# Negated row maxima of the softmax: turned head by head and copied by ScalarE into the query slots

## The chip, the cores and the metric

The kernel runs on all 8 cores of one Trainium2 chip, one batch element on each core, with no exchange between cores. The time is device microseconds of the slowest core. A verdict of faster or slower stands for a difference of over 2%.

## The reference, cut to what matters

Each core computes one transformer layer, a residual with a layer norm, a quantised feed-forward product, and another residual with a layer norm, on 1024 tokens of 256 features. The part that the change touches is the causal attention of 16 heads of width 16:

```python
Q = jnp.einsum('bsd,dhr,hre->bhse', x, q_U, q_V) + q_b[None, :, None, :]
K = jnp.einsum('bhsr,hrd->bhsd', Pk, k_V) + k_b[None, :, None, :]
scores = jnp.einsum('bhse,bhte->bhst', Q, K) * scale
scores = jnp.where(causal[None, None], scores, -1000000000.0)
attn = jax.nn.softmax(scores, axis=-1)
ctx = jnp.einsum('bhst,bhtd->bhsd', attn, V)
```

Behind it stand the output projection, a layer norm, a feed-forward block with GELU, the residual sums, and the product with both operands rounded to 8-bit floats.

## The kernel before, in words

**Slots.** Queries and keys are split into three bf16 parts each, and the six products of parts that count are laid below each other, so a head takes 96 partitions of `slots` (`KS = 96`). Three more partitions (96 to 98, `KS` to `KM`) hold ones on the side of the keys and, on the side of the queries, three bf16 parts of the negated row maximum. One product over 99 partitions thus gives scores from which the row's maximum has been taken away, and ScalarE can apply the exponential straight from PSUM.

**Blocks.** Queries come in four chunks (0 to 511, 512 to 767, 768 to 895, 896 to 1023) and heads in four groups of four; a block is one chunk with one group, so there are 16, in the order chunk by chunk. For a block there are two passes. In the first, TensorE makes scores of 128 queries at a time (L934) and VectorE takes their maxima (L1147, L1150; L1158 joins two halves of the keys). GpSimd splits the negated maxima into three bf16 parts (L726 to L733, tile `m_part`). TensorE turns them, one transpose for each tile of 128 queries with all 4 heads in it (12 rows, L872, called by `max_rows`), ScalarE copies the 12 rows to `m_rows` (L773), and SyncE issues one transfer for each head that brings 3 rows to partitions 96 to 98 of that head's query slot (L644). In the second pass TensorE multiplies keys with queries (L955, and L958 for the mask on the diagonal), ScalarE takes exponentials into `probs` (L785), and TensorE multiplies with the values (L971). The first product of a block's second pass waits for `m_placed`.

**Order.** A planner (`schedule`) writes one order of steps for each engine from estimated durations and ranks; each engine then runs its list strictly in that order. The first pass of a block has the rank of a block that lies `MAX_LEAD` (3.012) earlier, so it runs about three blocks ahead of the second pass. Two banks of PSUM take the scores of the second pass (`S_RING = 2`), three those of the first (`A_RING = 3`), and two (`PX_BANKS`) everything else while attention lasts: `max_rows`, the turns of the block's result (`out_norm`), and the products of the layers behind. A step that wants a bank waits for the reader of the bank's last user (`free_bank`).

**SyncE.** All transfers go through SyncE's one queue. In its list stand, beside the transfers of maxima: `place` (L617, the split queries and keys to a scratch in DRAM), `fetch` (L631, from there to the slots; 6 transfers for each half of the tokens and each group of heads), the loads of the weights of the layers behind (L634 to L637), and the stores. The planner lets `fetch` of the second half come after the transfers of maxima of block 0 (groups 0 and 1) or block 1 (groups 2 and 3).

Of the kernel before, what the change touches and what calls it, by code (L numbers as in the profile page):

```python
# [21 lines left out]
P = 128  # L22
# [15 lines left out]
MROWS = 3  # L38
# [46 lines left out]
def halves(c):  # L85

    return tiles(c)[-1] // TH + 1
# [10 lines left out]


def max_units(c):  # L100

    return [(hh, i, part) for hh in range(HG) for i in tiles(c) for part in range(1 + (i >= TH))]
# [38 lines left out]
def schedule():  # L141
# [13 lines left out]
    def ps(ns):  # L155
        return ns / 2.4
# [10 lines left out]
    for hf in range(2):  # L167
# [5 lines left out]
        for f in range(2):  # L173
            for w in range(2):
                a, rank = (hf, f, w), RANK_QK[hf][f]
                step("qk", a, "pe", 1740, rank, [("fold_t.out", (w,)), ("x1_t.out", (hf, C - 1))], "px")
                step("qk.hi", a, "act", 600, rank, [("qk", a)] + [("written", (0, f))] * hf)
                k = len(pending["qk.hi"])
                step("qk.rest", a, "dve", 1100, rank, [("qk.hi", a)] + ([pending["qk.lo"][k - 3]] if k > 2 else []))
                step("qk.lo", a, "pool", 1200, rank, [("qk.rest", a)])  # L180
            step("place", (hf, f), "sp", 500, rank, [("qk.lo", (hf, f, 1))])
            info[("written", (hf, f))] = ("dma", DMA + 1400, 0, [("place", (hf, f))], None)
            for g in range(f * G // 2, (f + 1) * G // 2):
                step("fetch", (hf, g), "sp", 3300, rank + (8 if hf else 0), [("written", (hf, f))] + [("max_place", (g // 2,))] * hf)
                info[("placed", (hf, g))] = ("dma", DMA + 1200, 0, [("fetch", (hf, g))], None)
# [16 lines left out]
    for b, (c, g) in enumerate(BLOCKS):  # L202
# [8 lines left out]
        if halves(c) > 1:  # L211
            step("max_join", (b,), "dve", 250, early, [("max.out", (b, len(units) - 1))])
        step("max_parts", (b,), "pool", 1200, early,
             [("max_join", (b,)) if halves(c) > 1 else ("max.out", (b, len(units) - 1))] + [("max_rows", (b - 2,))] * (b > 1))
        step("max_rows", (b,), "pe", 60 * n, early, [("max_parts", (b,))], "px")
        step("max_rows.out", (b,), "act", 60 + 0.84 * w, early, [("max_rows", (b,))] + [("m_placed", (b - 2,))] * (b > 1))
        step("max_place", (b,), "sp", 1900, early, [("max_rows.out", (b,))])
        info[("m_placed", (b,))] = ("dma", DMA, 0, [("max_place", (b,))], None)
        at_once = heads_at_once(c)
        for j in range(key_steps(c)):  # L220
            lo, diag = diagonal(c, j)
            used = probs_used(b, j)
            for u in range(HG // at_once):
                a = (b, j, u)
                step("scores", a, "pe", ps(at_once * (w - lo + P * diag)), rank + RANK_SCORES, [("m_placed", (b,))], "scores")
                step("exp", a, "act", 60 + (0.84 * (w - lo) + 8) * at_once, rank, [("scores", a)] + ([("values", values[used - 1])] if used else []))
# [149 lines left out]
def build(nc, hidden, q_UT, k_UT, v_UT, qkv_V, out_UT, out_V, fc1_U, fc1_V, fc2_U, fc2_V, ffn_w, columns, rows,  # L376
# [12 lines left out]
    with ExitStack() as ctx:  # L389
# [21 lines left out]
        trash = sb("trash", [P, TRASH, HALF], BF16)  # L411
        m_rows = sb("m_rows", [MROWS * HG, 2, BANK], BF16)
        mx = sb("mx", [P, 2, TH, HG])
# [124 lines left out]
        mt_pe, mt_sb = sem("mt_pe"), sem("mt_sb")  # L538
        m_placed = [sem(f"m_placed{b}") for b in range(len(BLOCKS))]
        scores_pe, exp_done, pv_pe = sem("scores_pe"), sem("exp_done"), sem("pv_pe")  # L540
# [50 lines left out]
        def _(sp):  # L591
# [46 lines left out]

            def max_place(b):
                c, g = BLOCKS[b]  # L640
                q0, w = CHUNKS[c]
                sp.wait_ge(mt_sb, th("max_rows", b))
                for hh in range(HG):
                    sp.dma_start(queries(slice(KS, KM), g * HG + hh, q0, w), m_rows[MROWS * hh:MROWS * (hh + 1), b % 2, 0:w]).then_inc(m_placed[b], 16)  # L644

            def store(c):
# [4 lines left out]

            run(sp, {"place": place, "fetch": fetch, "max_place": max_place, "store": store})
            for c in range(NC):
# [3 lines left out]
        def _(pool):  # L657
# [57 lines left out]
            def max_parts(b):  # L715
# [8 lines left out]

                need(pool, mt_pe, b - 1)
                pool.tensor_scalar(part[:, :, :, 0], m, -1.0, None, ALU.mult).then_inc(neg_max, 1)  # L726
# [13 lines left out]
        def _(act):  # L740
# [26 lines left out]

            def max_rows(b):
                w = CHUNKS[BLOCKS[b][0]][1]
                need(act, mt_pe, th("max_rows", b))  # L770
                if b >= 2:
                    need(act, m_placed[b - 2], HG * 16)
                act.activation(m_rows[:, b % 2, 0:w], psum("max_rows", b)[0:MROWS * HG, :].bitcast(BF16)[:, 0:w], ACT.Copy).then_inc(mt_sb, 1)  # L773

# [77 lines left out]
        def _(pe):  # L852
# [83 lines left out]

            def max_rows(b):
                dst = free_bank("max_rows", b)[0:MROWS * HG, :].bitcast(BF16)
                need(pe, neg_max, (b + 1) * PARTS_STEPS)
                turn(dst, [m_part[:, b % 2, i, :, :].rearrange(flat) for i in range(len(tiles(BLOCKS[b][0])))], ident_b, mt_pe)  # L940

            def scores(b, j, u):
# [324 lines left out]
```

## Time and profile before

| | |
|---|---|
| three runs | 289.33, 291.94, 292.89 us; median 291.94 us |
| profiled execution | span 287.8 us (core 2, the slowest of 283.6 to 287.8 us) |
| own time of the profiled execution | the page gives its span alone; the median of the runs lies 4.1 us above it |
| busy, share of the span | PE 249.0 us (87%), DVE 177.4 (62%), ACT 141.7 (49%), POOL 78.4 (27%) |
| chain that ended last | PE 53%, DMA 19%, SyncE's queue 8%, DVE 8%, issue 6%, POOL 3%, ACT 1% |
| on that chain, transfers of maxima | 4% (slots<-m_rows), and 1% for issuing them (L644) |
| mean granted TensorE clock | 0.926 on core 2, 0.934 and 0.936 as medians of the two dies |

Busy time of PE counts each product from its start to its modelled end, and neighbours overlap, so 87% says little about how full the engine is; the gaps say more. [...]

### The profile page before, as it was taken

What the parts mean: (1) busy time and instruction counts of PE and PEld (TensorE: products, weight loads), DVE (VectorE), ACT (ScalarE), POOL (GpSimd) and SP (SyncE); (2) the same over time, 40 slices, a digit from 0 to 9 for tenths busy, and PEclk for the clock granted to TensorE, in tenths of its full rate; (3) what the DMA queues carried; (4) which work ended last, traced back from release to release, by engine and by line L of the source; (5) the groups of instructions that cost most, each with busy time, mean ns of one, the idle gap of its engine ahead of it and who ended that gap; (6) DMA issues with size and microseconds to landing.
All of it is one profiled execution on the core that took longest, in us unless ns stands there. A gap on an engine that the chain in (4) does not pass through costs nothing.

```text
span 287.8 us, 6463 instructions; the slowest of 8 cores (283.6 to 287.8 us)
## 1 busy us (share of the span) xinstructions
PE 249.0 (87%) x2283; PEld 148.1 (51%) x2283; DVE 177.4 (62%) x551; ACT 141.7 (49%) x296; POOL 78.4 (27%) x147
## 2 busy tenths in 40 slices
PE   7088990899892998799999999999899999999991
PEld 7054650546440543446654345357466665658981
DVE  3215990379771798468794327987948687422375
ACT  1033420010461665468376716867577677886411
POOL 3922611049630100101321002176201216100131
PEclk9659998599796899599999999999799999999999
DMA  4896385351352582000000000000100000010001
GB/s 95 181 211 148 109 163 136 116 187 53 91 153 99 138 199 72 2 1 3 2 2 1 1 3 0 2 1 3 54 24 1 0 4 2 4 39 3 2 0 36
DMA packets 15223, 16.85 MB, mean 59 GB/s; under 512 B 3704, under 2 KB 13400, under 8 KB 15192
## 3 DMA queue, kind: packets, MB, share of 16 engines
q1 hardware_dynamic: 15192, 16.45, 22.6%
q8 instruction: 18, 0.29, 0.4%
q14 instruction: 13, 0.11, 0.2%
HBM read 12.15 MB, written 4.19 MB: 57 GB/s over the span
## 4 chain that ended last, share of the span: by engine, by line
PE 53%; DMA 19%; SPq 8%; DVE 8%; issue 6%; POOL 3%; ACT 1%; POOLq 0%; DVEq 0%; ACTq 0%
PE bank L955 12%; PE bank L971 12%; PE bank L934 8%; DMA early_u<-v_UT 6%; DMA scratch<-early_p 5%; PE bank L1015 4%; SPq L631 4%; DMA slots<-m_rows 4%; PE bank L1021 4%; PE bank L872 4%; PE bank L989 4%; DMA slots<-scratch 3%; PE bank L958 2%; SPq L644 1%; DVE st L1092 1%
## 5 line engine op out<-in xcount | busy, mean ns | idle before, releaser
L785 ACT ACTIVATE probs<-bank 128x512 f32<-128x512 f32 (+3 forms) x172 | 85.5, 525 | 47.2 <-PE bank L958 35.7
L1150 DVE CUSTOM_DVE_ANT_0 trash<-bank,mask 128x128 bf16<-128x128 f32 (+3 forms) x128 | 59.0, 486 | 37.6 <-PE bank L934 37.4
L955 PE MATMUL bank<-slots 99*128 99x128 bf16 (+3 forms) x400 | 63.5, 253 | 9.6 <-DMA slots<-m_rows 9.5
L934 PE MATMUL bank<-slots 96*128 96x512 bf16 (+1 forms) x192 | 56.7, 347 | 10.5 <-DMA slots<-scratch 7.9
L955 PEld LDWEIGHTS bank<-slots 99*128 99x128 bf16 x400 | 31.1, 100 | 40.4 <-issue 19.9
L1147 DVE TENSOR_REDUCE mx<-bank 128x1 f32<-128x512 f32 x64 | 43.9, 687 | 10.2 <-PE bank L934 9.7
L971 PE MATMUL bank<-probs,vs 128*17 128x128 f32 (+3 forms) x800 | 48.8, 332 | 0.1
L934 PEld LDWEIGHTS bank<-slots 96*128 96x128 bf16 x192 | 18.5, 102 | 28.5 <-issue 12.8
L726 POOL TENSOR_SCALAR m_part<-mx 128x4 bf16<-128x4 f32 (+2 forms) x16 | 4.0, 253 | 94.9 <-DVE mx L1158 78.5
L958 PE MATMUL bank<-mask_t,ident_b 128*128 128x128 bf16 x128 | 25.0, 232 | 0.0
L856 PE MATMUL bank<-warm_zero 128*128 128x128 bf16 x295 | 22.6, 234 | 1.6 <-DVE bank L1048 1.6
L971 PEld LDWEIGHTS bank<-probs,vs 128*17 128x17 f32 x800 | 15.0, 97 | 15.6 <-issue 8.6
L856 PEld LDWEIGHTS bank<-warm_zero 128*128 128x128 bf16 x295 | 20.4, 106 | 2.2 <-DVE bank L1048 1.6
L686 POOL TENSOR_TENSOR rstd<-var_eps,half_neg 128x1 f32<-128x1 f32 (+2 forms) x14 | 11.2, 796 | 34.2 <-DVE var_eps L1104 33.9
L766 ACT ACTIVATE early_p<-bank,cols 128x512 bf16<-128x512 f32 x8 | 5.5, 687 | 28.3 <-PE bank L911 28.3
L1015 PE MATMUL bank<-early_p,w1v 128*128 128x128 f32 (+2 forms) x64 | 16.1, 386 | 0.1
L820 ACT ACTIVATE early_u<-bank,cols 128x128 f32<-128x128 f32 (+2 forms) x32 | 13.4, 480 | 5.5 <-PE bank L1015 5.5
L1021 PE MATMUL bank<-early_u,w2u 128*128 128x128 f32 (+2 forms) x64 | 15.2, 383 | 0.0
L958 PEld LDWEIGHTS bank<-mask_t,ident_b 128*128 128x128 bf16 x128 | 13.2, 103 | 3.1 <-issue 1.5
L695 POOL TENSOR_TENSOR early_p<-qk_rest,early_p 128x512 bf16<-128x512 f32 x8 | 9.4, 1170 | 19.5 <-DVE early_p L1126 19.4
L883 PE MATMUL bank<-early_u,v_blk 96*32 96x256 f32 x48 | 4.1, 472 | 8.9 <-DMA early_u<-q_UT 7.9
L1166 DVE RECIPROCAL rden<-bank 128x4 f32<-128x4 f32 (+2 forms) x16 | 3.3, 205 | 13.5 <-PE bank L872 13.4
(113 smaller groups left out, 324.6 us busy)
## 6 DMA issues: line engine op xcount, KB each, us to landing
scratch<-early_p SPq DMA_DIRECT2D x4, 768.0 KB, 6.6
slots<-scratch SPq DMA_DIRECT2D x16, 192.0 KB
slots<-scratch SPq DMA_DIRECT2D x16, 128.0 KB
x<-hidden SPq DMA_DIRECT2D x2, 512.0 KB, 9.8
slots<-scratch SPq DMA_DIRECT2D x16, 64.0 KB
early_u<-q_UT SPq DMA_DIRECT2D x1, 768.0 KB, 11.3
early_u<-k_UT SPq DMA_DIRECT2D x1, 768.0 KB, 13.0
early_u<-v_UT SPq DMA_DIRECT2D x1, 768.0 KB, 16.9
```

Of the source, the lines that this page charges most:

```text
L631: sp.dma_start(slots[DH * r0:DH * (r0 + n), w, hf, g * HG:(g + 1) * HG, :].rearrange("p h s -> p (h s)"), src).then_inc(placed[hf][g], 16)
L785: act.activation(p[:, u * at_once:(u + 1) * at_once, lo:w], ps[:, :, lo:w], ACT.Exp, scale=SCALE).then_inc(exp_done, 1)
L820: act.activation(hid(c)[:, f, :], psum("fc1_v", c, f)[:, 0:w], ACT.Gelu_apprx_tanh, bias=fc1b[:, f:f + 1]).then_inc(gelu_ok, 1)
L856: pe.matmul(bank[PO][:, 0:P], warm_zero[:, :], warm_zero[:, :], start=True, stop=True)
L934: pe.matmul(dst[:, 0:k1 - k0], queries(slice(0, KS), g * HG + hh, i * P, P), keys(slice(0, KS), g * HG + hh, k0, k1 - k0), start=True, sto ...
L955: last = pe.matmul(dst[:, k * w + lo:(k + 1) * w], keys(slice(0, KM), h, j * P, P), queries(slice(0, KM), h, q0 + lo, w - lo), start=True, ...
L958: last = pe.matmul(dst[:, k * w + lo:k * w + lo + P], ident_b[:, :], mask_t[:, :], start=False, stop=True)
L971: last = pe.matmul(bank[po][32 * hh:32 * hh + DH + 1, lo:w], vs[:, j, g * HG + hh, :], p[:, hh, lo:w], start=(j == 0), stop=(j == key_step ...
L1015: pe.matmul(dst[:, 0:w], w1v[:, f * P:(f + 1) * P], u_mem[:, place_of(c)], start=True, stop=True).then_inc(hid_pe, 1)
L1021: last = pe.matmul(dst[:, 0:CHUNKS[c][1]], w2u[:, f, :], hid(c)[:, f, :], start=(f == 0), stop=(f == F - 1))
L1147: dve.tensor_reduce(dst, a[:, :], AX.X, ALU.max).then_inc(row_max, 1)
L1150: dve.tensor_tensor_reduce(trash[:, k % TRASH, 0:w], a[:, 0:w], mask[:, HALF - w:HALF], 1.0, 3.0 * NEG, ALU.add, ALU.max, dst).then_inc(ro ...
```

## The change: what it does

The turn takes each head by itself: 3 rows out of a transpose, always at partitions 0 to 2 of the bank, with the tiles and heads of a bank side by side along its free dimension (up to 1024 bf16 in a bank, `heads_a_bank`). ScalarE copies them from there to partitions 96 to 98 of the query slots, for all heads of the bank in one instruction. In chunk 0 a block needs two banks and two copies (two heads each), in the other chunks one bank and one copy. The transfers, the tile `m_rows` and the semaphores `m_placed` are gone; the second pass waits for ScalarE's copy. The planner gets the new steps with their estimated durations, and `fetch` of the second half stands after the copy instead of the transfer.

```diff
+def heads_a_bank(c):
+    return min(HG, 2 * BANK // CHUNKS[c][1])
...
-                step("fetch", (hf, g), "sp", 3300, rank + (8 if hf else 0), [("written", (hf, f))] + [("max_place", (g // 2,))] * hf)
+                step("fetch", (hf, g), "sp", 3300, rank + (8 if hf else 0), [("written", (hf, f))] + [("max_rows.out", (g // 2, 1))] * hf)
...
-        step("max_rows", (b,), "pe", 60 * n, early, [("max_parts", (b,))], "px")
-        step("max_rows.out", (b,), "act", 60 + 0.84 * w, early, [("max_rows", (b,))] + [("m_placed", (b - 2,))] * (b > 1))
-        step("max_place", (b,), "sp", 1900, early, [("max_rows.out", (b,))])
-        info[("m_placed", (b,))] = ("dma", DMA, 0, [("max_place", (b,))], None)
+        per = heads_a_bank(c)
+        for u in range(HG // per):
+            step("max_rows", (b, u), "pe", 60 * n * per, early, [("max_parts", (b,))], "px")
+            step("max_rows.out", (b, u), "act", 220 + 0.84 * w * per, early, [("max_rows", (b, u))] )
...
-                step("scores", a, "pe", ..., [("m_placed", (b,))], "scores")
+                step("scores", a, "pe", ..., [("max_rows.out", (b, HG // per - 1))], "scores")
...
-            def max_place(b):
-                sp.wait_ge(mt_sb, th("max_rows", b))
-                for hh in range(HG):
-                    sp.dma_start(queries(slice(KS, KM), g * HG + hh, q0, w), m_rows[MROWS * hh:MROWS * (hh + 1), b % 2, 0:w]).then_inc(m_placed[b], 16)
...
-                act.activation(m_rows[:, b % 2, 0:w], psum("max_rows", b)[0:MROWS * HG, :].bitcast(BF16)[:, 0:w], ACT.Copy).then_inc(mt_sb, 1)
+                act.activation(slots[KS:KM, 0, q0 // HALF, h:h + per, q0 % HALF:q0 % HALF + w],
+                               psum("max_rows", b, u)[0:MROWS, :].bitcast(BF16)[:, 0:per * w].rearrange("p (h s) -> p h s", h=per),
+                               ACT.Copy).then_inc(mt_sb, 1)
...
-                turn(dst, [m_part[:, b % 2, i, :, :].rearrange(flat) for i in range(len(tiles(BLOCKS[b][0])))], ident_b, mt_pe)
+                turn(dst, [m_part[:, b % 2, i, hh, :] for hh in range(u * per, (u + 1) * per)
+                           for i in range(len(tiles(BLOCKS[b][0])))], ident_b, mt_pe)
...
-                    pe.wait_ge(m_placed[b], HG * 16)
+                    need(pe, mt_sb, th("max_rows", b, HG // heads_a_bank(c) - 1))
```

## Rows read from the trace of the kernel before

**Rows 1.** Waits: who waited for whom, total us, times, longest.

```profile
PE bank L955 <- DMA slots<-m_rows: 9.5, 3, 6.0
```

**Rows 2.** Timeline of PE: first product of the second pass, blocks 0 to 4.

```profile
74.39 0.38 PE L955 MATMUL bank<-slots 99*128 99x512 bf16 x1 [1.23 <-DMA slots<-m_rows]
...
91.77 0.58 PE L955 MATMUL bank<-slots 99*128 99x512 bf16 x1 [5.97 <-DMA slots<-m_rows]
...
103.70 0.39 PE L955 MATMUL bank<-slots 99*128 99x512 bf16 x1
...
116.70 0.59 PE L955 MATMUL bank<-slots 99*128 99x512 bf16 x1 [2.27 <-DMA slots<-m_rows]
...
129.21 0.39 PE L955 MATMUL bank<-slots 99*128 99x256 bf16 x2
```

**Rows 3.** Chain that ended last: the two longer transfers; start us, us, what.

```profile
83.73 7.90 DMA slots<-m_rows
...
111.93 4.63 DMA slots<-m_rows
```

**Rows 4.** Timeline of SyncE's queue: start us, us until the issue ended.

```profile
73.54 8.03 SPq L631 DMA_DIRECT2D slots<-scratch  x12
81.61 2.76 SPq L644 DMA_DIRECT2D slots<-m_rows  x4
...
92.91 6.95 SPq L631 DMA_DIRECT2D slots<-scratch  x12
...
101.36 8.31 SPq L637 DMA_DIRECT2D w2v<-fc_V  x1
```

**Rows 5.** Timeline of PE: the turn of block 0.

```profile
67.76 0.39 PE L872 MATMUL bank<-ident_b,m_part 128*12 128x128 bf16 x4
```

**Rows 6.** Tile m_part: its turns on PE; ns min/median/max.

```profile
L872 PE MATMUL bank<-ident_b,m_part x32: 216/219/222, 67.8 to 246.4; 128*12 128x128 bf16 x32
```

**Rows 7.** Lines by form, ACT: the copies of maxima; busy us, mean ns.

```profile
L773 ACT ACTIVATE m_rows<-bank 12x512 bf16<-12x512 bf16 x4 | 2.3, 587 | 7.4 <-PE bank L872 7.2
...
L773 ACT ACTIVATE m_rows<-bank 12x128 bf16<-12x128 bf16 x8 | 2.1, 259 | 3.0 <-PE bank L872 2.9
...
L773 ACT ACTIVATE m_rows<-bank 12x256 bf16<-12x256 bf16 x4 | 1.5, 369 | 0.6 <-PE bank L872 0.6
```

**Rows 8.** Windows: length, busy (count) of PE, PEld, DVE, ACT, POOL, PEclk, DMA, GB/s.

```profile
68.00:74.39 6.39, 5.08 (x50) 3.08 (x48) 6.25 (x30) 0.59 (x1) 5.73 (x12) 1.00 0.11 42
74.39:91.77 17.38, 11.41 (x84) 5.26 (x85) 9.67 (x40) 7.67 (x18) 5.16 (x11) 0.81 0.46 136
91.77:103.70 11.93, 11.79 (x91) 5.51 (x91) 8.48 (x31) 7.33 (x18) 1.13 (x5) 0.85 0.59 142
103.70:116.70 13.00, 10.53 (x90) 4.86 (x90) 10.13 (x34) 7.18 (x19) 1.06 (x5) 0.96 0.38 101
116.70:129.29 12.59, 12.55 (x87) 5.84 (x88) 7.71 (x25) 7.44 (x18) 1.05 (x5) 0.77 0.00 0
129.29:240.00 110.71, 107.83 (x1043) 61.31 (x1044) 78.32 (x223) 72.07 (x140) 27.93 (x57) 0.98 0.02 7
```

**Rows 9.** Waits of PE's weight loads, 91.77 to 129.29 us.

```profile
PEld bank L955 <- ACT probs L785: 7.3, 18, 0.9
```

**Rows 10.** The same view, 129.29 to 240 us.

```profile
PEld bank L955 <- ACT probs L785: 7.0, 21, 0.4
```

**Rows 11.** Waits of ACT, 91.77 to 129.29 us.

```profile
ACT probs L785 <- PE bank L958: 20.0, 18, 6.9
```

**Rows 12.** Windows: VectorE at its densest, and a stretch with turns.

```profile
100.00:112.00 12.00, 11.79 (x105) 5.52 (x104) 10.15 (x34) 7.81 (x21) 1.06 (x5) 1.00 0.65 161
...
124.00:137.00 13.00, 12.96 (x118) 7.01 (x117) 9.75 (x32) 9.89 (x24) 1.05 (x5) 1.00 0.01 2
```

**Rows 13.** Timeline of PE: turns within 124 to 137 us.

```profile
130.82 0.63 PE L872 MATMUL bank<-ident,o_sb 128*128 128x128 f32 x4
133.41 0.28 PE L872 MATMUL bank<-ident_b,m_part 128*12 128x128 bf16 x2
```

More of the change, by code:

```diff
@@ L213, in schedule @@
         step("max_parts", (b,), "pool", 1200, early,
-             [("max_join", (b,)) if halves(c) > 1 else ("max.out", (b, len(units) - 1))] + [("max_rows", (b - 2,))] * (b > 1))
-        step("max_rows", (b,), "pe", 60 * n, early, [("max_parts", (b,))], "px")
-        step("max_rows.out", (b,), "act", 60 + 0.84 * w, early, [("max_rows", (b,))] + [("m_placed", (b - 2,))] * (b > 1))
-        step("max_place", (b,), "sp", 1900, early, [("max_rows.out", (b,))])
-        info[("m_placed", (b,))] = ("dma", DMA, 0, [("max_place", (b,))], None)
+             [("max_join", (b,)) if halves(c) > 1 else ("max.out", (b, len(units) - 1))] + [("max_rows", (b - 2, HG // heads_a_bank(BLOCKS[b - 2][0]) - 1))] * (b > 1))
+        per = heads_a_bank(c)
+        for u in range(HG // per):
+            step("max_rows", (b, u), "pe", 60 * n * per, early, [("max_parts", (b,))], "px")
+            step("max_rows.out", (b, u), "act", 220 + 0.84 * w * per, early, [("max_rows", (b, u))] )
         at_once = heads_at_once(c)
@@ L224, in schedule @@
                 a = (b, j, u)
-                step("scores", a, "pe", ps(at_once * (w - lo + P * diag)), rank + RANK_SCORES, [("m_placed", (b,))], "scores")
+                step("scores", a, "pe", ps(at_once * (w - lo + P * diag)), rank + RANK_SCORES, [("max_rows.out", (b, HG // per - 1))], "scores")
                 step("exp", a, "act", 60 + (0.84 * (w - lo) + 8) * at_once, rank, [("scores", a)] + ([("values", values[used - 1])] if used else []))
@@ L411, in build @@
         trash = sb("trash", [P, TRASH, HALF], BF16)
-        m_rows = sb("m_rows", [MROWS * HG, 2, BANK], BF16)
         mx = sb("mx", [P, 2, TH, HG])
@@ L538, in build @@
         mt_pe, mt_sb = sem("mt_pe"), sem("mt_sb")
-        m_placed = [sem(f"m_placed{b}") for b in range(len(BLOCKS))]
         scores_pe, exp_done, pv_pe = sem("scores_pe"), sem("exp_done"), sem("pv_pe")
@@ L637, in fetch @@
                     sp.dma_start(w2v[:, :], fc2_V).then_inc(loaded["fc"], 16)
-            def max_place(b):
-                c, g = BLOCKS[b]
-                q0, w = CHUNKS[c]
-                sp.wait_ge(mt_sb, th("max_rows", b))
-                for hh in range(HG):
-                    sp.dma_start(queries(slice(KS, KM), g * HG + hh, q0, w), m_rows[MROWS * hh:MROWS * (hh + 1), b % 2, 0:w]).then_inc(m_placed[b], 16)
             def store(c):
@@ L650, in store @@
                              h_sb[:, tiles(c)[0]:tiles(c)[-1] + 1, :]).then_inc(stored[c], 16)
-            run(sp, {"place": place, "fetch": fetch, "max_place": max_place, "store": store})
+            run(sp, {"place": place, "fetch": fetch, "store": store})
             for c in range(NC):
@@ L723, in max_parts @@
                     need(pool, row_max, th("max", b, len(max_units(c)) - 1))
-                need(pool, mt_pe, b - 1)
+                if b > 1:
+                    need(pool, mt_pe, th("max_rows", b - 2, HG // heads_a_bank(BLOCKS[b - 2][0]) - 1))
                 pool.tensor_scalar(part[:, :, :, 0], m, -1.0, None, ALU.mult).then_inc(neg_max, 1)
@@ L766, in qk, with max_rows @@
                 act.activation(parts[:, f, w, 0, :], psum("qk", hf, f, w)[:, :], ACT.Identity, bias=(qb, kb)[w][:, f:f + 1]).then_inc(qk_hi, 1)
[L768 to L772, printed above, removed]
-                act.activation(m_rows[:, b % 2, 0:w], psum("max_rows", b)[0:MROWS * HG, :].bitcast(BF16)[:, 0:w], ACT.Copy).then_inc(mt_sb, 1)
+            def max_rows(b, u):
+                c, g = BLOCKS[b]
+                q0, w = CHUNKS[c]
+                per = heads_a_bank(c)
+                h = g * HG + u * per
+                need(act, mt_pe, th("max_rows", b, u))
+                act.activation(slots[KS:KM, 0, q0 // HALF, h:h + per, q0 % HALF:q0 % HALF + w],
+                               psum("max_rows", b, u)[0:MROWS, :].bitcast(BF16)[:, 0:per * w].rearrange("p (h s) -> p h s", h=per),
+                               ACT.Copy).then_inc(mt_sb, 1)
             def exp(b, j, u):
@@ L935, in row_scores, with max_rows @@
                           start=True, stop=True).then_inc(max_pe, 1)
-            def max_rows(b):
-                dst = free_bank("max_rows", b)[0:MROWS * HG, :].bitcast(BF16)
+            def max_rows(b, u):
+                per = heads_a_bank(BLOCKS[b][0])
+                dst = free_bank("max_rows", b, u)[0:MROWS, :].bitcast(BF16)
                 need(pe, neg_max, (b + 1) * PARTS_STEPS)
-                turn(dst, [m_part[:, b % 2, i, :, :].rearrange(flat) for i in range(len(tiles(BLOCKS[b][0])))], ident_b, mt_pe)
+                turn(dst, [m_part[:, b % 2, i, hh, :] for hh in range(u * per, (u + 1) * per)
+                           for i in range(len(tiles(BLOCKS[b][0])))], ident_b, mt_pe)
             def scores(b, j, u):
```

## The prediction

> **What bounds the kernel now.** I read the waits first, then the timeline around the ones that the change touches, then windows cut at the blocks. In the waits the reader is to see that PE stood three times, 9.5 us together, for transfers of maxima [rows 1], although there are 16 blocks: the first pass runs some three blocks ahead, and 13 times the transfer was long done. The timeline gives the places: the first products of blocks 0, 1 and 3 waited 1.23, 5.97 and 2.27 us [rows 2]. The chain says why: the last transfer of block 1 needed 7.90 us to land, that of block 3 4.63 us [rows 3], and both started late, because SyncE's queue held them back. Block 1's were issued at 81.61, right behind 12 fetches that took 8.03 us to issue, and block 3's stood behind one weight load whose issue took 8.31 us [rows 4]. So the stretch from 68 to 129 us is bounded by a queue, not by an engine; of its 61.3 us, VectorE is busy 42.2 and ScalarE 30.2 [rows 8]. After it, PE is busy 107.83 of 110.71 us [rows 8], and no transfer of maxima is waited for.
>
> **What goes away.** Four terms, all in that stretch.
>
> First, block 0's start. Its turn begins at 67.76 [rows 5]. Four turns take 0.39 us and one 0.22 [rows 5, 6], so the step from one to the next is (0.39 - 0.22) / 3 = 0.057 us. The first eight of the new sixteen end after 0.39 + 4 x 0.057 = 0.62 us, at 68.38. A copy of 1024 columns is not in the trace; 128, 256 and 512 columns take 259, 369 and 587 ns [rows 7], 0.85 ns for a column, so 587 + 512 x 0.85 gives 1.02 us. Two copies end near 70.5, where block 0 can begin instead of at 74.39: 3.9 us. The least is the wait itself, 1.23, should the work beside it set the pace; I take 3.9, as VectorE's and PE's lists have other work in between.
>
> Second and third, 5.97 us ahead of block 1 and 2.27 ahead of block 3 [rows 2]. What is late next in their place: VectorE's maxima. Block 1's maxima are ready before block 0's second pass ends, so the wait goes whole.
>
> Fourth, the clock. Blocks begin at 74.39, 91.77, 103.70, 116.70 and 129.21 [rows 2]. [...] Against block 2, the others lose 0.68 + 1.20 + 1.78 = 3.7 us. The ends are 0 and 3.7; I take 3.7, since block 2 is the nearest row for a block without a stall ahead.
>
> Together 3.9 + 6.0 + 2.3 + 3.7 = 15.9 us; the waits alone are 9.5.
>
> SyncE also loses 64 issues, and the second `place` moves ahead of transfers that it stood behind. I cost that at nothing: the fetches it releases are needed only by the maxima of blocks 6 and 7, and should they be late it is PE's list that stands (a rival below).
>
> **What is added.** TensorE turns 128 times instead of 32 (per block 16, 8, 4 and 4 in the four chunks instead of 4, 2, 1, 1). 96 more by 0.057 us are 5.5 us. The ends are 0, if they fill gaps in which PE waits for ScalarE anyway, and 96 x 0.22 = 21 if nothing overlapped; the rows show overlap, and PE has hardly a gap later, so I take 5.5.
> [...]
>
> ScalarE copies 3 partitions of 1024 columns where it copied 12 of fewer: chunk 0, 4 x (2 x 1.02 - 0.587) = 5.8 us; chunk 1, 4 x (1.02 - 0.369) = 2.6; chunks 2 and 3, 8 x (0.587 - 0.259) = 2.6. Together 11.0. Behind a copy in ScalarE's list stand exponentials, and PE waits for these with only two banks for scores. How much of 11.0 reaches the end is the open cost: nothing to all of it. Between 91.77 and 129.29 PE waited 7.3 us for exponentials [rows 9], a fifth of the time, and ScalarE waited 20.0 us for PE [rows 11]; after that 7.0 of 111 us [rows 10], a fifteenth. A piece put in makes such waits likelier, so I take a third of 5.8 and a tenth of 5.2: 2.5 us. Both ends stay in the range.
>
> In chunk 0 the two turns of a block take both banks of the ring that `out_norm` uses too, so PE may wait for a copy: 0 to 4 x 1.02 = 4.1 us. I take 0: the planner sees the bank and can put other steps first.
>
> VectorE has 42.2 us of work between 68 and 129.29 [rows 8], which would now have to fit in about 61.3 - 15.9 + 2.7 (half the turns) + 1.9 = 50 us, a busy share of 0.84. The densest stretch shows 10.15 of 12 us, 0.85 [rows 12]. It is just possible; I add 1.0 us, with ends 0 and what the second rival gives.
>
> **The sum.** -15.9 + 5.5 + 2.5 + 1.0 = -6.9 us. The profiled span of 287.8 becomes 280.9. The runs' median lies 4.1 us above that span, and that is not touched: 291.9 - 6.9 = 285.0 us, 2.4% faster. About 2% is what a measurement here tells from no change, which is 286.1 us.
>
> **The rivals.**
> VectorE takes over. If its share in the first chunk stays at the 0.75 that it has over blocks 1 to 3 without the 2.27 wait (26.3 of 35.3 us, [rows 2, 8]), the 42.2 us need 56.3 instead of 50; that costs 6.3 us in place of the 1.0 taken: 290 us. For it speaks that the first pass and the second share PE's list in fixed order; against it the 0.85 seen [rows 12]. Chance 0.18.
>
> A new wait in a new order. The planner writes another order from its estimates, and PE may meet a transfer again: the maxima of block 4 need the fetch issued from 73.54, of which the trace shows only that transfers issued behind it had landed by 83.73 + 7.90 = 91.6 [rows 3, 4]. These maxima run beside block 1, which now begins near 70.5 + 11.4 = 81.9. One wait of the size seen, 2.3 to 6.0 us [rows 2], gives 287 to 291. For it: that transfers land later than the planner expects is what caused all three waits. Chance 0.22.
>
> Slower: ScalarE's list becomes the turn of the two score banks. Each of the 20 copies then delays exponentials by its whole added length, 11.0 us, and only the bare waits come back: -9.5 + 5.5 + 11.0 = +7.0, 299 us. It decides from where nine tenths of the added copy time lie on the path (-9.5 + 5.5 + 11.0 x 0.89 = +5.8). Against it: ScalarE waited 20.0 us for PE where the copies are longest [rows 11]. Chance 0.07.
>
> The turns let the clock fall. If each of the four groups of 16 turns in chunk 0 cost what the fall ahead of block 3 cost, 1.8 us, that is 7.1: 292 us. Against it: 124 to 137 us holds at least six turns and a granted clock of 1.00 [rows 12, 13]. Chance 0.03.
> [...]
>
> The change doing nothing (the wait hidden anyway) is excluded for three blocks by the waits themselves and holds for the other 13.
>
> **The numbers.** The forecast has 0.50 and by itself reaches from 280 (no cost on ScalarE or VectorE, 291.9 - 15.9 + 5.5 = 281.5, and some turns in gaps of PE) to 288 (half of ScalarE's 11.0, 5.5 instead of 2.5). The first two rivals reach to 291, the last to 292, so 280 to 292 leaves out about 0.18: the slower case, and unforeseen gains. Faster by over 2% (under 286.1): most of the forecast, 0.40, and a little of the others, 0.06. Slower by over 2% (above 297.8): 0.07, and 0.02 for orders worse than one wait. The rest, 0.45, is within 2%.
>
> **What would show it.** Right: no wait of PE for a transfer at L955; block 0's first product near 70.5 and block 4's near 118; the copies near 1.02 us; the granted clock near 1 from 75 to 125 us; from block 4 on, distances a few us longer than before. Wrong: block 4 starting later than 122, with VectorE's share under 0.8 (first rival) or PE waiting at L934 for slots<-scratch (second); PE's waits for exponentials grown from 14 us by over 8 (third).

## The result, and the profile after

The changed kernel is slower: 306.74 us median (306.39 to 307.28) against 291.37 us (289.33 to 292.89), a ratio of 1.0555 with a 95% interval of 1.0502 to 1.0608. The profiled execution has a span of 304.7 us against 287.8, so 16.9 us were lost; the forecast had 6.9 won.

The transfers of maxima are gone as intended, and the wait of [rows 1] with them. The waits of the changed kernel show two others (who waited for whom: total us, times, longest):

```profile
ACT slots L772 <- PE bank L873: 26.0, 6, 18.7
...
PE bank L935 <- DMA slots<-scratch: 18.5, 2, 10.2
```

The first says that ScalarE's copy stood 18.7 us for a turn, the second that TensorE stood 10.2 us for a fetch. The timeline of TensorE in the changed kernel (start us, us, engine, line, operation, tiles, count, idle before) has the places of both:

```profile
67.07 0.61 PE L873 MATMUL bank<-ident_b,m_part 128*3 128x128 bf16 x8
...
84.53 2.34 PE L857 MATMUL bank<-warm_zero 128*128 128x128 bf16 x39
86.80 1.06 PE L873 MATMUL bank<-ident_b,m_part 128*3 128x128 bf16 x16
...
89.28 0.39 PE L959 MATMUL bank<-slots 99*128 99x512 bf16 x1
...
103.38 0.58 PE L935 MATMUL bank<-slots 96*128 96x512 bf16 x1 [10.23 <-DMA slots<-scratch]
```

The first half of block 0's turn runs at 67.07, as early as the turn of [rows 5]. The second half starts at 86.80, 19.7 us later, though its operand is the same tile. So block 0's first product stands at 89.28 and not at 74.39 [rows 2]. Just ahead of the late half TensorE only multiplies zeros, for 2.3 us (84.53 to 86.87) and at a granted clock of 1.00. Then 10.23 us go inside block 0's second pass, ahead of a product of the first pass (block 4's maxima), which waits for keys and queries of the second half of the tokens.

What the second half of the turn waited for is seen on VectorE, in its timeline in the changed kernel:

```profile
85.67 0.08 DVE L1154 DVE_READ_ACCUMULATOR2_ANT mx<- 128x1 f32 x1
85.67 0.74 DVE L1127 SCALAR_TENSOR_TENSOR qk_rest<-bank,cols,early_p 128x512 f32<-128x512 f32 x1
```

At 85.67 + 0.74 = 86.41 VectorE has read a bank of PSUM, 0.4 us before the turn. It is the last `qk.rest`: the second parts of the queries and keys of the second half of the tokens, step (1, 1, 1). What VectorE did before it is in a window of the changed kernel (columns as in [rows 8]):

```profile
66.40:85.67 19.27, 18.53 (x190) 11.74 (x188) 18.91 (x91) 1.01 (x1) 9.45 (x17) 1.00 0.06 22
```

It was busy 18.91 of 19.27 us, with maxima of the blocks behind block 0 (ScalarE, in the same stretch, 1.01 us). The product that this step reads had taken the second of the two `PX_BANKS` before block 0's turn. The ring gives its banks strictly in turn, so whoever comes second behind that product has to wait for VectorE.

SyncE's queue in the changed kernel (start us, us until the issue ended):

```profile
36.72 23.12 SPq L634 DMA_DIRECT2D slots<-scratch  x24
59.96 28.61 SPq L620 DMA_DIRECT2D scratch<-early_p  x2
88.62 21.84 SPq L634 DMA_DIRECT2D slots<-scratch  x24
```

The two `place` of the second half of the tokens hold the queue until 88.57: the second one needs the parts that come out of the same `qk.rest`. Behind them stand all 24 fetches of that half, the first of which were issued from 73.54 in [rows 4]. That is the 10.23 us.

The windows, cut at the first products of blocks 0 to 4, show where the time was lost (columns as in [rows 8]); first the changed kernel:

```profile
89.28:113.99 24.71, 13.60 (x103) 6.19 (x102) 4.86 (x16) 11.30 (x22) 1.28 (x6) 0.72 0.55 144
113.99:124.47 10.48, 10.05 (x92) 4.83 (x90) 8.07 (x26) 7.63 (x18) 1.05 (x5) 1.00 0.58 144
124.47:135.22 10.75, 10.44 (x93) 4.73 (x93) 8.22 (x28) 7.74 (x19) 1.04 (x5) 1.00 0.06 17
135.22:145.98 10.76, 10.45 (x93) 4.74 (x93) 8.23 (x28) 7.76 (x19) 1.04 (x5) 1.00 0.01 2
145.98:304.70 158.72, 148.99 (x1621) 91.80 (x1620) 94.14 (x269) 101.97 (x206) 36.30 (x70) 0.99 0.03 8
```

and the kernel before, from its block 4 on:

```profile
129.21:287.80 158.59, 148.92 (x1607) 92.51 (x1606) 99.63 (x291) 98.55 (x207) 38.36 (x75) 0.98 0.03 9
```

Block 4 starts 145.98 - 129.21 = 16.8 us later, and from there both kernels need the same 158.7 and 158.6 us. Of the 16.8, block 0's start is 89.28 - 74.39 = 14.9; the four blocks of chunk 0 last 56.7 us against 54.8, the other 1.9. Block 0 lasts 24.71 us against 17.38, while blocks 1 to 3 last 32.0 against 37.4, at a granted clock of 1.00. These three do not show what the added turns cost: their own turns all ran between 86.80 and 93.15, before and in block 0, and their maxima were done before block 0 began. So the loss lies at block 0's start and inside block 0, in one late bank and one late fetch.

### The profile page after: what moved, and what is told of

It reads as the page before. It is cut to its first block, busy times and chain, and to the rows that moved or that the text cites. A ratio compares the mean times of both kernels' runs of the same rounds, so it can differ in the third digit from the quotient of the medians.

```text
span 304.7 us, 6855 instructions; the slowest of 8 cores (297.4 to 304.7 us)
## 1 busy us (share of the span) xinstructions
PE 262.0 (86%) x2514; PEld 156.5 (51%) x2514; DVE 178.1 (58%) x551; ACT 152.1 (50%) x300; POOL 77.1 (25%) x147
## 4 chain that ended last, share of the span: by engine, by line
PE 63%; DMA 12%; DVE 8%; issue 6%; SPq 5%; ACT 3%; POOL 2%; POOLq 0%; DVEq 0%; ACTq 0%
PE bank L975 14%; PE bank L959 13%; PE bank L935 12%; DMA slots<-scratch 7%; DMA early_u<-v_UT 5%; PE bank L873 4%; PE bank L1019 4%; PE bank L993 3%; PE bank L1025 3%; SPq L634 3%; PE bank L857 2%; PE bank L962 2%; PE bank L912 2%; DVE trash L1154 1%; ACT probs L786 1%
## 5 line engine op out<-in xcount | busy, mean ns | idle before, releaser
L935 PE MATMUL bank<-slots 96*128 96x512 bf16 (+1 forms) x192 | 54.0, 337 | 22.0 <-DMA slots<-scratch 18.5
L959 PE MATMUL bank<-slots 99*128 99x128 bf16 (+3 forms) x400 | 60.9, 248 | 1.3 <-ACT probs L786 1.0
L975 PE MATMUL bank<-probs,vs 128*17 128x128 f32 (+3 forms) x800 | 49.7, 329 | 0.1
L959 PEld LDWEIGHTS bank<-slots 99*128 99x128 bf16 x400 | 30.2, 98 | 34.4 <-ACT probs L786 17.7
L935 PEld LDWEIGHTS bank<-slots 96*128 96x128 bf16 x192 | 17.8, 98 | 43.2 <-issue 22.1
L857 PE MATMUL bank<-warm_zero 128*128 128x128 bf16 x430 | 31.5, 224 | 1.6 <-DVE bank L1052 1.6
L772 ACT ACTIVATE slots<-bank 3x1024 bf16<-3x1024 bf16 (+1 forms) x20 | 16.4, 838 | 26.3 <-PE bank L873 26.0
L857 PEld LDWEIGHTS bank<-warm_zero 128*128 128x128 bf16 x430 | 27.8, 101 | 2.5 <-DVE bank L1052 1.6
L962 PE MATMUL bank<-mask_t,ident_b 128*128 128x128 bf16 x128 | 24.1, 225 | 0.0
```

The costliest lines, as they stand in the source:

```text
L772: act.activation(slots[KS:KM, 0, q0 // HALF, h:h + per, q0 % HALF:q0 % HALF + w], psum("max_rows", b, u)[0:MROWS, :].bitcast(BF16)[:, 0:pe ...
L857: pe.matmul(bank[PO][:, 0:P], warm_zero[:, :], warm_zero[:, :], start=True, stop=True)
L935: pe.matmul(dst[:, 0:k1 - k0], queries(slice(0, KS), g * HG + hh, i * P, P), keys(slice(0, KS), g * HG + hh, k0, k1 - k0), start=True, sto ...
L959: last = pe.matmul(dst[:, k * w + lo:(k + 1) * w], keys(slice(0, KM), h, j * P, P), queries(slice(0, KM), h, q0 + lo, w - lo), start=True, ...
L962: last = pe.matmul(dst[:, k * w + lo:k * w + lo + P], ident_b[:, :], mask_t[:, :], start=False, stop=True)
L975: last = pe.matmul(bank[po][32 * hh:32 * hh + DH + 1, lo:w], vs[:, j, g * HG + hh, :], p[:, hh, lo:w], start=(j == 0), stop=(j == key_step ...
```

## The experiments

Two theories. **Bank**: the second half of block 0's turn inherits a bank whose reader VectorE puts off, and SyncE's order follows from the same step; the turns and copies themselves cost little. **Work**: the added turns and longer copies set the time (by their length, the clock or the two banks for scores), and the late turn is a symptom of the planner's new order.

**e1, the late reader early.** The last `qk.rest` gets a rank ahead of the maxima, nothing else:

```diff
-                step("qk.rest", a, "dve", 1100, rank, [("qk.hi", a)] + ([pending["qk.lo"][k - 3]] if k > 2 else []))
+                step("qk.rest", a, "dve", 1100, -30 if a == (1, 1, 1) else rank, [("qk.hi", a)] + ([pending["qk.lo"][k - 3]] if k > 2 else []))
```

> The changed kernel with one rank of the planner altered: VectorE's step qk.rest (1, 1, 1), which reads the last product of queries and keys out of its PSUM bank, gets rank -30 instead of 48.354, so it runs ahead of the maxima of block 1 instead of behind those of block 3. Theory (bank): block 0's second turn waited 19 us only for that bank, and the fetches of the second half stood behind the same step. Then the second turn follows the first, block 0's first product comes near 72 to 75 us instead of 89.3, PE waits for no fetch at 103, block 4 begins near 118 instead of 146, and the time is 276 to 286 us. Rival (added work): the 96 turns and the longer copies (5.5 + 11 us) are themselves what the 15.4 us are lost to, and the late start only moves slack about; then the time stays at 300 us or more, with block distances over 12 us in chunk 0.

Measured: 282.77 us, a ratio to before of 0.9697 (0.9647 to 0.9748). Timeline of VectorE, then of TensorE, in e1:

```profile
67.04 0.75 DVE L1127 SCALAR_TENSOR_TENSOR qk_rest<-bank,cols,early_p 128x512 f32<-128x512 f32 x1
```

```profile
69.41 1.05 PE L873 MATMUL bank<-ident_b,m_part 128*3 128x128 bf16 x16 [0.32 <-POOL m_part L730]
...
72.61 0.38 PE L959 MATMUL bank<-slots 99*128 99x512 bf16 x1
```

The reader comes 18.6 us earlier, all sixteen turns of block 0 run in one go when GpSimd has the operand, and the second pass starts at 72.61. One rank takes 24.0 us out of the changed kernel. Windows of e1 at the blocks:

```profile
72.61:85.48 12.87, 11.73 (x100) 5.71 (x99) 10.69 (x50) 8.33 (x18) 7.91 (x18) 1.00 0.52 136
85.48:99.86 14.38, 13.63 (x127) 7.00 (x126) 12.12 (x46) 10.65 (x22) 1.48 (x7) 1.00 0.23 73
99.86:111.01 11.15, 10.57 (x95) 5.08 (x93) 9.17 (x31) 7.84 (x19) 1.05 (x5) 1.00 0.85 189
111.01:121.72 10.71, 10.52 (x95) 5.21 (x95) 8.34 (x30) 7.91 (x19) 1.04 (x5) 1.00 0.16 52
121.72:281.40 159.68, 150.31 (x1639) 93.04 (x1637) 98.31 (x286) 103.97 (x206) 37.10 (x75) 0.99 0.03 8
```

Within these blocks no product waits for a fetch. Block 4 begins at 121.72, later than the 118 expected and 24.3 us earlier than in the changed kernel.

**e2, one bank.** The two turns of a block of chunk 0 use one bank, the second after ScalarE's copy of the first; the rank of `qk.rest` stays late.

```diff
-            step("max_rows", (b, u), "pe", 60 * n * per, early, [("max_parts", (b,))], "px")
+            step("max_rows", (b, u), "pe", 60 * n * per, early, [("max_parts", (b,))] + [("max_rows.out", (b, u - 1))] * (u > 0), None if u else "px")
...
-                dst = free_bank("max_rows", b, u)[0:MROWS, :].bitcast(BF16)
+                dst = (psum("max_rows", b, 0) if u else free_bank("max_rows", b, 0))[0:MROWS, :].bitcast(BF16)
```

> The changed kernel, but the two turns of a block in chunk 0 use one bank of the ring, one after the other (the second waits for ScalarE's copy of the first), so the ring is used once for each block, as before the change. The same number of turns and copies. Theory (bank): the second turn of block 0 comes about 1.1 us behind the first, block 0's first product near 71 us, block 1's turn waits for qk.rest near 79 us as in the kernel before; 276 to 286 us. Rival (added work): 300 us or more.

Measured: 284.45 us, 0.9765 (0.97 to 0.9829). This is the cleanest proof, because the reader still comes behind both halves of the turn (at 74.97; the planner's new order has it sooner than the 85.67 of the changed kernel). Timeline of TensorE, then of VectorE, in e2:

```profile
68.21 0.61 PE L875 MATMUL bank<-ident_b,m_part 128*3 128x128 bf16 x8
...
70.11 0.61 PE L875 MATMUL bank<-ident_b,m_part 128*3 128x128 bf16 x8
```

```profile
74.97 0.75 DVE L1131 SCALAR_TENSOR_TENSOR qk_rest<-bank,cols,early_p 128x512 f32<-128x512 f32 x1
```

Both halves of block 0's turn are done before the last `qk.rest` runs, and the second pass starts at 71.96. The two halves stand 1.90 us apart, with the copy of 1.01 us between them (at 68.85). That is the wait that the prediction had priced, and it costs little.

**e3, SyncE's order alone.** In the changed kernel's list for SyncE the fetches of groups 0 and 1 stand ahead of the second `place`; TensorE's and VectorE's lists stay.

```diff
+            late = [("fetch", (1, 0)), ("fetch", (1, 1))]
+            mine = [e for e in ORDER if e[0] in ("place", "fetch", "store") and e not in late]
+            at = mine.index(("place", (1, 1)))
+            sp_order = mine[:at] + late + mine[at:]
...
```

> The changed kernel, with SyncE's list alone altered: the fetches of the second half for groups 0 and 1 stand ahead of the second write to the scratch, as in the kernel before. All other engines' lists are the same. Theory (bank): two losses come one after the other. Block 0's first product stays at 89.3 us (the bank), but the wait of 10.2 us for the fetch at 103.4 us goes; 296 to 299 us. If the fetch were the whole cause: 291 us or less. Rival (added work): the wait is slack and goes elsewhere; 303 to 307 us.

Measured: 298.03 us, 1.0241 (1.0173 to 1.031). SyncE's queue in e3:

```profile
72.71 7.44 SPq L634 DMA_DIRECT2D slots<-scratch  x12
88.10 0.38 SPq L620 DMA_DIRECT2D scratch<-early_p  x1
92.22 6.92 SPq L634 DMA_DIRECT2D slots<-scratch  x12
```

The fetches go out at 72.71 and from block 0's start on no product waits for one any more, but block 0 still starts at 89.18. So of the 24.0 us that e1 took out, 8.7 (306.74 - 298.03) belong to the order on SyncE and the remaining 15.3 to the bank and what else the rank moves.

**e4, the late bank in the kernel before.** The kernel before, transfers and all, with chunk 0's turn split in two turns of two tiles, each with a bank and a copy of its own (`turns` is 2 in chunk 0, otherwise 1).

```diff
-        step("max_rows", (b,), "pe", 60 * n, early, [("max_parts", (b,))], "px")
+        k = turns(c)
+        for u in range(k):
+            step("max_rows", (b, u), "pe", 60 * n // k, early, [("max_parts", (b,))], "px")
...
```

> The kernel before, transfers kept, with the turn of each block in chunk 0 split into two turns of two tiles each in two banks of the ring, copied by two instructions of 256 columns. No turn is added (32), and ScalarE gains only 4 x 0.15 us. Theory (bank): two banks a block are enough to be late: block 0's second turn waits for the bank of the last product of queries and keys, and block 0's first product comes at 85 us or later; 298 to 312 us. Rival (added work): nothing of note is added, so 289 to 293 us as before.

Measured: 303.13 us, 1.0395 (1.0337 to 1.0453). Timeline of TensorE in e4, the two halves:

```profile
66.78 0.28 PE L880 MATMUL bank<-ident_b,m_part 128*12 128x128 bf16 x2
...
86.50 0.39 PE L880 MATMUL bank<-ident_b,m_part 128*12 128x128 bf16 x4
```

The same gap of 19.7 us, with no more turns than before and no copy to the slots, and block 0 starts at 91.84. The second bank, with the order that the planner then writes, makes the old kernel 4% slower. Part of the loss is again late fetches, as in the changed kernel: TensorE waits for them 4.42 us at 103.74 and 5.25 us at 130.37.

**e5, the early reader in the kernel before.** The rank of e1 in the kernel before, so that the change can be judged against an equal.

```diff
-                step("qk.rest", a, "dve", 1100, rank, [("qk.hi", a)] + ([pending["qk.lo"][k - 3]] if k > 2 else []))
+                step("qk.rest", a, "dve", 1100, -30 if a == (1, 1, 1) else rank, [("qk.hi", a)] + ([pending["qk.lo"][k - 3]] if k > 2 else []))
```

> The kernel before, with the same one rank altered as in the run with the early reader (qk.rest (1, 1, 1) at -30). It tells how much of that run's 282.8 us belongs to the change. Theory (the change is worth its two waits, the bank hides it): block 1's turn comes earlier, near 74 instead of 79.7 us, so its transfers are issued ahead of or among the fetches and the 5.97 us wait shrinks, but block 3's transfers still stand behind the weight loads; 285 to 291 us, and the change then brings 1 to 3%. Rival (the rank alone is the gain): 283 us or less, the change itself worth nothing.

Measured: 289.68 us, 0.9942 (0.9912 to 0.9973). Timeline of TensorE in e5:

```profile
78.02 0.39 PE L872 MATMUL bank<-ident_b,m_part 128*12 128x128 bf16 x4
92.82 0.59 PE L955 MATMUL bank<-slots 99*128 99x512 bf16 x1 [7.01 <-DMA slots<-m_rows]
```

The waits for transfers of maxima stay (9.9 us in all, against 9.5). Block 1's turn did not come near 74 us, as expected, and its wait grew to 7.01 us instead of shrinking. So the early reader by itself is worth about half a per cent, and the change on top of it 0.9697 / 0.9942 = 0.975: 2.5% faster.

**e6, every turn twice.** e1 with each transpose of the maxima issued twice into the same columns, 128 more.

```diff
-                turn(dst, [m_part[:, b % 2, i, hh, :] for hh in range(u * per, (u + 1) * per)
-                           for i in range(len(tiles(BLOCKS[b][0])))], ident_b, mt_pe)
+                srcs = [m_part[:, b % 2, i, hh, :] for hh in range(u * per, (u + 1) * per) for i in range(len(tiles(BLOCKS[b][0])))]
+                for k, src in enumerate(srcs):
+                    pe.transpose(dst[:, k * P:(k + 1) * P], src, ident_b[:, :])
+                turn(dst, srcs, ident_b, mt_pe)
```

> The run with the early reader, with every turn of maxima done twice into the same place (256 instead of 128 transposes, order of the steps unchanged). The forecast put 0.057 us on each of the 96 added turns, all on the path: by that 128 more cost 7.3 us, 290.1 us. If turns fill gaps in which TensorE waits for ScalarE: 283 to 285 us.

Measured: 287.98 us, 0.9917 (0.9888 to 0.9946), 5.2 us more than e1. Windows of e6, chunk 0 and the rest:

```profile
71.15:123.82 52.67, 50.02 (x475) 26.62 (x475) 40.41 (x156) 34.75 (x75) 10.67 (x33) 1.00 0.42 103
123.82:285.90 162.08, 152.75 (x1687) 95.74 (x1685) 98.23 (x286) 104.03 (x206) 37.22 (x75) 0.99 0.03 8
```

Chunk 0 in e1, in one window from 72.61 to 121.72, has 411 instructions of TensorE in 49.11 us, here 475 in 52.67: 64 more for 3.6 us, 0.056 us each. The rest has 48 more for 2.4 us, 0.050 each. The other 16 lie ahead of block 0, which begins 11.27 us behind the last but one `qk.rest`, in e1 10.38: 0.9 us, 0.056 each. Together these are 6.9 us, close to the 7.3 that were expected with every turn on the path. The spans differ by only 4.5 (285.9 - 281.4), because e6's profiled core came to that `qk.rest` 2.35 us sooner (59.88 against 62.23). The clock stays at 1.00 in chunk 0 with twice the turns. So a turn costs about what the gap between two turns says, and not a fall of the clock.

**e7, every copy twice.** e1 with each copy preceded by one of the same shape and bank into a tile that nothing reads; 12 x 1.006 + 8 x 0.585 = 16.8 us more of ScalarE.

```diff
+                act.activation(m_dump[:, 0:per, 0:w], psum("max_rows", b, u)[0:MROWS, :].bitcast(BF16)[:, 0:per * w].rearrange("p (h s) -> p h s", h=per),
+                               ACT.Copy).then_inc(dumped, 1)
                 act.activation(slots[KS:KM, 0, q0 // HALF, h:h + per, q0 % HALF:q0 % HALF + w],
...
```

> The run with the early reader, with each of ScalarE's 20 copies of maxima done twice (the first into a tile that nobody reads), 16.4 us of ScalarE's time added, steps in the same order. The forecast took a third of the added time in chunk 0 and a tenth behind: 8 x 1.01 / 3 + (4 x 1.01 + 8 x 0.585) / 10 = 2.7 + 0.9 = 3.6 us, 286.4 us. The slower rival of the forecast (copies hold up the two banks of scores with their whole length) puts 12 to 16 us on it, 295 to 299 us. If ScalarE's gaps take them: 283 to 284 us.

Measured: 297.78 us, 1.0235 (1.0182 to 1.0289), 15.0 us more than e1, in the range of the dearer expectation. Timeline of ScalarE in e7, then its windows:

```profile
90.84 1.00 ACT L775 ACTIVATE m_dump<-bank 3x1024 bf16<-3x1024 bf16 x1
91.86 1.01 ACT L777 ACTIVATE slots<-bank 3x1024 bf16<-3x1024 bf16 x1
92.89 1.01 ACT L775 ACTIVATE m_dump<-bank 3x1024 bf16<-3x1024 bf16 x1
93.93 1.01 ACT L777 ACTIVATE slots<-bank 3x1024 bf16<-3x1024 bf16 x1
94.97 2.12 ACT L791 ACTIVATE probs<-bank 128x512 f32<-128x512 f32 x4
```

```profile
72.32:89.39 17.07, 14.81 (x99) 7.02 (x99) 10.09 (x46) 10.51 (x20) 6.38 (x16) 0.80 0.51 129
89.39:108.34 18.95, 14.95 (x127) 7.61 (x126) 12.60 (x47) 14.89 (x26) 1.48 (x7) 0.90 0.54 133
108.34:123.08 14.74, 13.27 (x95) 5.93 (x93) 9.33 (x31) 9.11 (x19) 1.05 (x5) 0.78 0.13 44
123.08:134.38 11.30, 10.68 (x95) 5.09 (x95) 8.46 (x30) 8.93 (x20) 1.04 (x5) 1.00 0.00 1
134.38:296.40 162.02, 151.54 (x1639) 92.62 (x1637) 98.32 (x286) 109.28 (x216) 37.12 (x75) 0.99 0.03 8
```

Chunk 0 grows from 49.11 to 62.06 us (134.38 - 72.32) with 8 more copies of 1.01 us: 13.0 us, 1.6 times their length. Four copies in a row, 4.1 us, hold up the exponentials: in chunk 0 TensorE's weight loads wait 15.1 us for them, in e1 5.4, and the granted clock is 0.80, 0.90 and 0.78 in blocks 0 to 2. TensorE is busy 53.7 us with 410 instructions where e1's 411 kept it busy 46.5 us, so some 7 of the 13.0 us go with the clock. Behind block 4, ten more copies cost 2.3 us. In e1 two copies in a row do not do this: its four blocks run at 1.00. Block 2 of e7 has 0.78 with only two in a row, behind two such blocks; why is open.

**e8, both remedies.** e1 and e2 together.

```diff
+                step("qk.rest", a, "dve", 1100, -30 if a == (1, 1, 1) else rank, [("qk.hi", a)] + ([pending["qk.lo"][k - 3]] if k > 2 else []))
...
+                dst = (psum("max_rows", b, 0) if u else free_bank("max_rows", b, 0))[0:MROWS, :].bitcast(BF16)
```

> The changed kernel with both remedies: reader early and one bank for a block's two turns. Theory (bank): each removes the same wait, so both together give about what one gives, 280 to 284 us; one bank makes the second turn wait for the first copy (about 1 us a block), which the lead of three blocks hides. If single-bank turning by itself frees the ring for the turns of the results: 278 to 280 us. Rival (added work): no difference beyond noise, as the added work is the same.

Measured: 282.59 us, 0.972 (0.9669 to 0.9771), no different from e1. With the reader early, the second bank costs nothing; the two remedies cure one thing.

**e9, three banks for scores.** e1 with one bank moved from the first pass to the second.

```diff
-A_RING, S_RING = 3, 2
+A_RING, S_RING = 2, 3
```

> The run with the early reader (282.8 us), with three banks for the scores of the second pass and two for those of the maxima (A_RING, S_RING = 2, 3 instead of 3, 2); the planner plans anew. Theory (ring of scores): the doubled copies cost nearly their whole length because two banks of scores let ScalarE run only one exponential behind TensorE; a third bank takes up a copy of 1 us, the distance of blocks in chunk 0 falls from 12.3 us to about 11, and the time to 276 to 281 us. Rival (ScalarE's list itself is full in chunk 0, or two banks starve the maxima): no gain, 282 to 290 us.

Measured: 292.55 us, 1.0022 (0.9992 to 1.0051), above what either side expected. Chunk 0 shrinks from 49.11 to 43.44 us (74.86 to 118.30), but the rest takes 172.30 us against 159.68. Inconclusive on what exactly holds chunk 0 in e1: the planner also moved work of the first pass out of chunk 0 here, so part of the 5.7 us may only have been put off. Clear is that the first pass starves on two banks: behind block 4, TensorE's weight loads waited 8.7 us in e9 for VectorE's maxima of long rows, where e1 had 2.8.

**e10, three banks in the shared ring.** The changed kernel with late `qk.rest`, one bank moved from the first pass to `PX_BANKS`.

```diff
-A_RING, S_RING = 3, 2
+A_RING, S_RING = 2, 2
...
-START_BANKS, PX_BANKS, TAIL_BANKS = (6, 7, 0, 1, 2, 3, 4), (6, 7), (6, 7, 0, 1, 2, 3, 4)
+START_BANKS, PX_BANKS, TAIL_BANKS = (6, 7, 0, 1, 2, 3, 4), (6, 7, 4), (6, 7, 0, 1, 2, 3, 4)
```

> The changed kernel without the altered rank, with a third bank in the ring of turns and projections and two instead of three banks for the maxima's scores. Theory (bank): with another buffer the second turn of block 0 no longer wants the bank of the last product of queries and keys; block 0's first product comes near 71 to 76 us, no wait for a fetch at 103 us, and the time is 278 to 290 us (two banks for maxima may cost a few us). Rival (it is the rank of that step on VectorE, not the bank, that matters): 300 us or more.

Measured: 291.02 us, 0.9989 (0.9952 to 1.0026). Block 0 starts at 74.49 and block 4 at 122.29, with no wait for a fetch between them, as theory Bank had it, though the time lies 1 us above its range. But this run proves less than e2: in the planner's new order the last `qk.rest` ran at 63.58 as well, so reader and bank changed together. What was won is spent behind block 4 (167.8 us against 158.7 in the changed kernel), again with two banks for the first pass.

**What they say together.** Bank holds: the loss goes when the reader comes early (e1), goes when the turn avoids the second bank (e2), and comes when the kernel before is given the second bank (e4). Work falls as the cause of the loss: e1 does all of the change's turns and copies in 282.77 us. e1 and e8 beat both kernels, by 3.0% and 2.8% over the kernel before. Against that kernel e2 is faster, and e3 and e7 are slower, with intervals that reach across the 2%.

## Why the prediction was wrong

The change is slower by 5.5% where 2.4% faster was forecast, and 306.74 lies outside the range. Step by step:

| | forecast | the change | e1 |
|---|---|---|---|
| first product of block 0 | 70.5 us | 89.28 | 72.61 |
| blocks 0 to 3 | 48.5 us (42.9 + 2.7 + 1.9 + 1.0) | 56.7 | 49.1 |
| from block 4 on | 161.8 us (158.6 + 2.7 + 0.5) | 158.7 | 159.7 |
| span | 280.9 us | 304.7 | 281.4 |

**The step that failed: "In chunk 0 the two turns of a block take both banks of the ring that `out_norm` uses too, so PE may wait for a copy: 0 to 4 x 1.02 = 4.1 us. I take 0: the planner sees the bank and can put other steps first."** The prediction saw that both banks are taken and bounded the wait by the reader that the change itself adds. But the bank is freed by the reader of its last user, and for block 0 that was VectorE's `qk.rest`, whose rank of 48.354 lies behind the maxima of several blocks. The two halves stood 19.7 us apart, nearly five times the upper bound. And the planner did put other steps first, some 17 us of maxima and fillers between the halves; that helps nothing when the step put off is the one that the whole second pass waits for.

A row of the kernel before had this reader in it, though not its price. Timelines of GpSimd, VectorE and TensorE in the kernel before:

```profile
74.23 0.23 POOL L733 TENSOR_TENSOR m_part<-m_rest,m_part 128x16 bf16<-128x16 f32 x1
```

```profile
78.11 0.74 DVE L1123 SCALAR_TENSOR_TENSOR qk_rest<-bank,cols,early_p 128x512 f32<-128x512 f32 x1
```

```profile
79.66 0.39 PE L872 MATMUL bank<-ident_b,m_part 128*12 128x128 bf16 x4
```

Block 1's turn had its operand at 74.46 and ran at 79.66, 0.8 us behind the release of the second bank. It was the first to take that bank, and by then block 0 was under way. The change lets block 0 take it. (For the old kernel itself the bank mattered little: in e5 the reader came at 65.15, and the turn moved only to 78.02.)

**A second step failed with it: "SyncE also loses 64 issues, and the second `place` moves ahead ... I cost that at nothing".** It said that the fetches are needed only by blocks 6 and 7, and left late ones to a rival. But the `place` also moved ahead of the fetches of groups 0 and 1. It waits for the same `qk.rest`, and behind it stood fetches that block 4's maxima need: 10.23 us of wait, worth 8.7 us of the total by e3. The diff had the reason in it: the planner may set `fetch` of the second half only behind `("max_rows.out", (g // 2, 1))`, the copy of the turn's second half, and that half had become late. The second rival, "A new wait in a new order", named this product and this transfer, and its sign (block 4 later than 122, TensorE waiting at the first pass for slots<-scratch) is what the trace shows. It was priced at 2.3 to 6.0 us, by waits for other transfers; and it was one of two new waits, the smaller one.

**What held, once the bank is out of the way (e1).** The waits of 5.97 and 2.27 us are gone, and so is the loss of the clock: 1.00 in all four blocks, where [rows 8] had 0.81, 0.85, 0.96 and 0.77. The 3.7 us that the forecast put on the clock are the differences of blocks 0 to 3 by the starts and waits of [rows 2], 11.41, 11.93, 10.73 and 12.51 us without the waits (42.9 in the table is 4 x 10.73); the kernel before had a granted clock of 0.50, as a share of full speed, from 76 to 78, from 90 to 94 and from 116 to 122 us, each time in or behind one of those waits. Block 0 started at 72.61 and not at 70.5, but 1.7 us of these 2.1 are the profiled core's: it came to the last but one `qk.rest` at 62.23, the core before at 60.57. From there to block 0's first product it is 10.38 us (10.36 to 10.38 on all eight cores) against 13.82, so 3.4 of the 3.9 us came. The copy of 1024 columns took 1.006 us against 1.02, and sixteen turns 1.05 us, so (1.05 - 0.217) / 15 = 0.056 us a turn against 0.057. The added cost in chunk 0 was 49.1 - 42.9 = 6.2 us against 5.6, and behind block 4 it was 1.1 us against 3.2. These are not clean sums, because first-pass work moved: chunk 0 of e1 holds 87 of its products where the kernel before had 72, and behind block 4 there are 80 against 84, 1.4 us less. Nor do the added turns lie half and half, as the sum had it: 12 lie ahead of block 0, 48 in chunk 0 and 36 behind it. The misses cancel (+2.1 + 0.6 - 2.1), so it is partly luck that 281.4 lies so near 280.9; e5 adds that about half a per cent of e1's gain is the early reader's own.

**The turns and the clock.** In e6, 64 and 48 more turns cost 0.056 and 0.050 us each, close to the 0.057 of the sum. The granted clock was 1.00 through chunk 0 with 64 turns (e1) and with twice as many (e6), so the rival of the falling clock is out. In groups of up to 32 turns between products there was no fall either (e6, 67.40 to 70.00 us: 1.00).

**ScalarE's copies: a third of 5.8 us and a tenth of 5.2.** The sum for chunk 0 came near (with the work that moved), but a fixed share does not hold: at the margin e7 paid 13.0 us for 8.1 us in chunk 0, and 2.3 us for ten copies later. The third rival (299 us) was not the cause here: TensorE's weight loads waited 17.7 us for exponentials in the changed kernel and 16.2 in the one before, not 8 us more. With every copy doubled its price was reached (e7, 297.78 us).

**VectorE takes over** did not come: in e1 it is busy 40.3 of the 49.1 us from block 0 to block 4, a share of 0.82, close to the 0.84 that the prediction asked of it. Its sign did come in the changed kernel (block 4 at 145.98, VectorE busy 29.4 of the 56.7 us before it, 0.52), but from another cause: the maxima of chunk 0 had been done while block 0 waited for its bank.

**Left open.** Why blocks 0 and 1 of e1 last 12.87 and 14.38 us and blocks 2 and 3 11.15 and 10.71. Block 1 has 127 products against 95, so it does first-pass work early; e9 shortens these blocks but pays later.

## What to carry to other kernels

When a change takes one more buffer of a ring that is used strictly in turn, look up who reads the buffer's last user, on which engine, and where that reader stands in its engine's list: its place sets the wait, not the length of the new steps. Do the same for each queue that a step is planned into, because a step that waits there holds everything behind it (here 24 fetches behind two `place` that took 28.61 us). And before a change is judged slower, take the new wait away by itself (here by one rank): the change was worth 2.5%, and the late bank with the order behind it cost 8.5% (306.74 against 282.77 us).

## What the runs showed of the hardware that was not expected

Copies added to ScalarE's list in front of exponentials cost 1.6 times their own length in chunk 0 (13.0 us for 8.1): TensorE waited behind them, and its granted clock was 0.80, 0.90 and 0.78 in blocks 0 to 2. The same blocks ran at 1.00 with half as many copies. A copy's time went by its columns and not by its partitions: 1.006 us for 3 x 1024, and 0.585 us for 3 x 512 against 0.587 for 12 x 512 [rows 7]. Fetches issued in a row of 24 took 21.84 / 24 = 0.91 us each on average (and 0.96 in the first half, 23.12 / 24), in a row of 12 only 7.44 / 12 = 0.62 (e3). The row of 24 slowed down on its way: its first 13 were out after 8.4 us (88.62 to 97.07), the other 11 took 13.4 us.
